# Distances of all pairs: products and penalties in one accumulation group, operations across PSUM banks

## The diff under test

The penalty is added in the accumulation group of the product: TensorE issues product and penalty of a bank one after the other, for one part at a time, after waiting for the block's `pd_pen` and for the part to be free. The clip therefore reads the raised value; a pair without an edge is clipped to `M_MAX`. Clip and minimum are one operation each for a whole part, reading across banks, in the order clip, minimum, join. On the diagonal one minimum with `own_most` replaces a product and a sum. The closing transposes, reductions and rows go in groups of four blocks.

```diff
--- before.py
+++ after.py
@@ -733,6 +733,9 @@
     return slice(SPANS[lo][0], SPANS[hi - 1][0] + SPANS[hi - 1][1])
 
 
+FOURS = [(b, min(b + 4, NBK)) for b in range(0, NBK, 4)]
+
+
@@ -745,21 +748,21 @@
         far = sb("pd_far", [P, P], BF16)
         top = sb("pd_top", [P, NP])
         lhs = sb("pd_lhs", [W66, 2, P])
-        dg = sb("pd_dg", [P, 2, P])
+        dg = sb("pd_dg", [P, 2, BANK])
         topc = sb("pd_topc", [P, 2, NBK])
         off = sb("pd_off", [P, P])
-        self_near = sb("pd_self_near", [P, P])
+        own_most = sb("pd_own_most", [P, P])
         self_least = sb("pd_self_least", [P, P])
         own_least = sb("pd_own_least", [P, 2, P])
         dn = ps("pd_dn", [P, 7, BANK])
         tp = dn[:, 2:4, :]
-        not_diag, diag_off = sem("pd_not_diag"), sem("pd_diag_off")
+        flat = dn[:, :, :].rearrange("p a b -> p (a b)")
+        not_diag = sem("pd_not_diag")
         root, added, logs = ([sem(f"pd_{x}{c}") for c in range(2)] for x in ("root", "added", "logs"))
         lhs_ready, loaded, stored, fixed, penned, leasted = (
             [sem(f"pd_{x}{s}") for s in range(2)]
             for x in ("lhs_ready", "loaded", "stored", "fixed", "penned", "leasted"))
-        prods, clipped, raised, lowered, topped = (
-            sem(f"pd_{x}") for x in ("prods", "clipped", "raised", "lowered", "topped"))
+        raised, clipped, lowered, topped = (sem(f"pd_{x}") for x in ("raised", "clipped", "lowered", "topped"))
         top_far, top_turned, top_taken, top_near, top_rooted, diag, row, row_out = (
             sem(f"pd_{x}") for x in ("top_far", "top_turned", "top_taken", "top_near", "top_rooted", "diag", "row",
                                      "row_out"))
@@ -793,7 +796,7 @@
             def _(pool):
                 def left(h, s):
 
-                    pool.wait_ge(prods, 2 * NS * h)
+                    pool.wait_ge(lowered, 4 * h + 2 * s)
                     nc.gpsimd.tensor_copy(lhs[:, s, :], k["hT"][0:W66, 1, bass.ds((2 * h + s) * P, P)])\
                       .then_inc(lhs_ready[s], 1)
 
@@ -806,30 +809,31 @@
                 def body(h, s):
                     n = 2 * h + s
                     pe.wait_ge(lhs_ready[s], h + 1)
-                    for i, (a, w) in enumerate(SPANS):
-
-                        pe.wait_ge(lowered, NS * n + i + 1)
-                        nc.tensor.matmul(dn[:, i, 0:w],
-                                         lhs[:, s, :], k["hT"][0:W66, 0, a:a + w],
-                                         start=True, stop=True).then_inc(prods, 1)
                     pe.wait_ge(penned[s], h + 1)
-                    for i, (a, w) in enumerate(SPANS):
-                        pe.wait_ge(clipped, NS * n + i + 1)
-                        nc.tensor.matmul(dn[:, i, 0:w], far[:, :], pen[:, s, a:a + w],
-                                         start=False, stop=True, skip_group_check=True).then_inc(raised, 1)
+                    for c, (lo, hi) in enumerate(PARTS):
+
+                        pe.wait_ge(lowered, 2 * n + c + 1)
+                        for i in range(lo, hi):
+                            a, w = SPANS[i]
+                            nc.tensor.matmul(dn[:, i, 0:w], lhs[:, s, :], k["hT"][0:W66, 0, a:a + w],
+                                             start=True, stop=False)
+                            nc.tensor.matmul(dn[:, i, 0:w], far[:, :], pen[:, s, a:a + w],
+                                             start=False, stop=True).then_inc(raised, 1)
                 over_blocks(pe, body)
-                pe.wait_ge(lowered, NS * (NBK + 1))
+                pe.wait_ge(lowered, 2 * (NBK + 1))
                 pe.wait_ge(topped, NBK)
-                for b in range(NBK):
-                    if b >= 2:
-                        pe.wait_ge(top_taken, b - 1)
-                    nc.tensor.transpose(tp[:, b % 2, 0:P], top[:, b * P:(b + 1) * P],
-                                        k["ident"][:, :]).then_inc(top_turned, 1)
-                for b in range(NBK):
-                    pe.wait_ge(diag, b + 1)
-                    if b >= 2:
-                        pe.wait_ge(row_out, b - 1)
-                    nc.tensor.matmul(dn[:, b % 2, 0:P], k["ones"][:, :], dg[:, b % 2, :],
+                for g, (lo, hi) in enumerate(FOURS):
+                    if g >= 2:
+                        pe.wait_ge(top_taken, g - 1)
+                    for b in range(lo, hi):
+                        last = nc.tensor.transpose(tp[:, g % 2, (b - lo) * P:(b - lo + 1) * P],
+                                                   top[:, b * P:(b + 1) * P], k["ident"][:, :])
+                    last.then_inc(top_turned, 1)
+                for g, (a, w) in enumerate(SPANS):
+                    pe.wait_ge(diag, g + 1)
+                    if g >= 2:
+                        pe.wait_ge(row_out, g - 1)
+                    nc.tensor.matmul(dn[:, g % 2, 0:w], k["ones"][:, :], dg[:, g % 2, 0:w],
                                      start=True, stop=True).then_inc(row, 1)
 
             @block.scalar
@@ -839,7 +843,7 @@
                     for c in range(2):
                         cs = columns(c)
 
-                        act.wait_ge(clipped, NS * n + PARTS[c][1])
+                        act.wait_ge(clipped, 2 * n + c + 1)
                         nc.scalar.activation(root1[:, s, cs], m[:, s, cs], ACT.Sqrt, bias=1.0).then_inc(root[c], 1)
                         act.wait_ge(root[c], 2 * n + 1)
                         nc.scalar.sqrt(m[:, s, cs], m[:, s, cs]).then_inc(root[c], 1)
@@ -864,9 +868,9 @@
                 nc.scalar.sqrt(topc[:, 0, :], topc[:, 0, :]).then_inc(top_rooted, 1)
                 act.wait_ge(top_near, 2)
                 nc.scalar.activation(topc[:, 0, :], topc[:, 1, :], ACT.Ln).then_inc(top_rooted, 1)
-                for b in range(NBK):
-                    act.wait_ge(row, b + 1)
-                    nc.scalar.copy(k["toprow"][:, b * P:(b + 1) * P], dn[:, b % 2, 0:P]).then_inc(row_out, 1)
+                for g, (a, w) in enumerate(SPANS):
+                    act.wait_ge(row, g + 1)
+                    nc.scalar.copy(k["toprow"][:, a:a + w], dn[:, g % 2, 0:w]).then_inc(row_out, 1)
 
             @block.vector
             def _(dve):
@@ -876,10 +880,9 @@
                     n = 2 * h + s
                     if not (isinstance(n, int) and n < 2):
                         dve.wait_ge(logs[c], n - 1)
-                    for i in range(*PARTS[c]):
-                        a, w = SPANS[i]
-                        dve.wait_ge(prods, NS * n + i + 1)
-                        V.tensor_scalar(m[:, s, a:a + w], dn[:, i, 0:w], M_MIN, M_MAX, ALU.max, ALU.min).then_inc(clipped, 1)
+                    cs = columns(c)
+                    dve.wait_ge(raised, NS * n + PARTS[c][1])
+                    V.tensor_scalar(m[:, s, cs], flat[:, cs], M_MIN, M_MAX, ALU.max, ALU.min).then_inc(clipped, 1)
 
                 def joined(h, s, c):
                     cs = columns(c)
@@ -892,38 +895,38 @@
                     here = bass.ds(n * P, P)
                     for c in range(2):
                         dve.wait_ge(logs[c], n + 1)
-                    V.tensor_tensor(out[:, s, here], out[:, s, here], off[:, :], ALU.mult).then_inc(diag_off, 1)
-                    dve.wait_ge(diag_off, n + 1)
-                    V.tensor_tensor(out[:, s, here], out[:, s, here], self_near[:, :], ALU.add).then_inc(fixed[s], 1)
+                    V.tensor_tensor(out[:, s, here], out[:, s, here], own_most[:, :], ALU.min).then_inc(fixed[s], 1)
 
                 def penalty(h, s):
 
                     n = 2 * h + s
                     dve.wait_ge(loaded[s], 16 * h + 16)
                     if not (isinstance(n, int) and n < 2):
-                        dve.wait_ge(raised, NS * (n - 1))
+                        dve.wait_ge(clipped, 2 * (n - 1))
                     V.tensor_scalar(pen[:, s, :], half[:, s, :], 0.0, None, ALU.is_equal).then_inc(penned[s], 1)
                     dve.wait_ge(penned[s], h + 1)
                     V.scalar_tensor_tensor(out=own_least[:, s, :], in0=pen[:, s, bass.ds(n * P, P)], scalar=BIG,
                                            in1=self_least[:, :], op0=ALU.mult, op1=ALU.add).then_inc(leasted[s], 1)
 
-                def lower(h, s):
+                def lower(h, s, c):
                     n = 2 * h + s
+                    cs = columns(c)
                     dve.wait_ge(topped, n)
-                    for i, (a, w) in enumerate(SPANS):
-                        dve.wait_ge(raised, NS * n + i + 1)
-                        V.tensor_tensor(top[:, a:a + w], top[:, a:a + w], dn[:, i, 0:w], ALU.min).then_inc(lowered, 1)
+                    V.tensor_tensor(top[:, cs], top[:, cs], flat[:, cs], ALU.min).then_inc(lowered, 1)
+
+                def own_lower(h, s):
+                    n = 2 * h + s
                     dve.wait_ge(leasted[s], h + 1)
-                    dve.wait_ge(lowered, NS * n + 2 * NS)
```

(43 more changed lines are left out.)

## What the kernel has to compute

```python
ma = (coef1[:, None] * u + coef2[:, None] * v) / den[:, None]
rn = jnp.sqrt(jnp.sum(ma * ma, axis=1))
e = -2.0 / sqrt_c0 * jnp.arctanh(jnp.clip(sqrt_c0 * rn, 1e-08, CLIP))
e_max = jax.ops.segment_max(e, row, num_segments=N)
e_max = jnp.where(jnp.isfinite(e_max), e_max, 0.0)
ex = jnp.exp(e - e_max[row])
denom = jax.ops.segment_sum(ex, row, num_segments=N)
attention = ex / (denom[row] + 1e-16)
```

## Where the time went without the edit

| what | value |
|---|---|
| median of three runs | 2952.64 us (2951.35 to 2956.76) |
| span of the profiled execution | 2949.4 us |
| busy in the span: PE, DVE, ACT, POOL | 63%, 72%, 62%, 34% |
| products of the distance blocks (L812), first and last start | 574.5 us, 912.2 us |
| first transpose of `pd_top` (L826), last copy of a row (L869) | 919.2 us, 955.7 us |

### Its profile

How to read it: one execution, slowest core, us unless ns; L and a number is a source line. 1 busy time by engine, 2 the same in 40 slices (tenths; PEclk the granted TensorE clock), 3 DMA queues, 4 the chain that set the end, 5 groups by cost and what they waited for, 6 DMA issues and landing times. The chain is left out here.

```text
span 2949.4 us, 37096 instructions
## 1 busy us (share of the span) xinstructions
PE 1851.5 (63%) x7042; PEld 1039.3 (35%) x7043; DVE 2135.1 (72%) x3760; ACT 1819.6 (62%) x2345; POOL 1009.8 (34%) x985
## 2 busy tenths in 40 slices
PE   3466665487876676378556666666666666640746
PEld 1243443333333222122234344434444344420746
DVE  4698896699996787579827677777777777756334
ACT  0077777388886444189647787888888788850010
POOL 1001010000000011032137777777777777753000
PEclk8688887577665899589867777787777777865868
DMA  2044544135443999056326666666666666640716
GB/s 88 23 167 150 181 162 174 45 139 190 172 180 124 377 371 360 1 195 230 131 84 190 191 191 194 202 198 202 193 196 201 189 197 200 202 136 18 281 66 224
DMA packets 303359, 517.07 MB, mean 175 GB/s; under 512 B 40978, under 2 KB 239458, under 8 KB 290458
## 3 DMA queue, kind: packets, MB, share of 16 engines
q1 hardware_dynamic: 269402, 421.04, 41.0%
q0 software_dynamic: 26720, 54.65, 7.8%
q10 hardware_dynamic: 7200, 40.96, 3.6%
HBM read 282.58 MB, written 236.39 MB: 176 GB/s over the span
## 5 line engine op out<-in xcount | busy, mean ns | idle before, releaser
L1814 POOL DMA_INDIRECT es_got<-w,es_idx x808 | 842.5, 1043 | 340.5 <-issue 331.6
L1950 PE MATMUL en_pv<-en_sq,avg 128*128 128x512 f32 x202 | 179.2, 984 | 349.1 <-ACT en_sq L2057 349.1
L1411 PE MATMUL acc<-src_hot,dst_hot 128*128 128x401 f16 x1008 | 229.6, 394 | 131.2 <-DVE src_hot L1383 101.9
L1383 DVE TENSOR_SCALAR src_hot<-iota,col_key 128x400 f16<-128x400 f16 x1008 | 248.9, 327 | 0.0
L812 PE MATMUL pd_dn<-hT,pd_lhs 66*128 66x512 f32 (+1 forms) x350 | 211.8, 778 | 32.8 <-DVE pd_top L915 27.5
L1411 PEld LDWEIGHTS acc<-src_hot,dst_hot 128*128 128x128 f16 x1008 | 148.8, 150 | 212.2 <-issue 192.1
L2085 ACT COPY es_rows<-es_rp 128x512 f32<-128x512 f32 x202 | 118.2, 585 | 150.9 <-PE es_rp L1932 148.6
L2014 DVE TENSOR_TENSOR es_lg<-es_dn,es_w2p 128x512 f32<-128x512 f32 x101 | 69.5, 688 | 188.7 <-PE es_w2p L1906 184.0
L1068 PE MATMUL ns_acc<-ns_w,ns_val 128*65 128x512 f32 (+1 forms) x350 | 160.2, 609 | 66.7 <-DVE ns_w L1028 66.7
L1950 PEld LDWEIGHTS en_pv<-en_sq,avg 128*128 128x128 f32 x202 | 40.3, 249 | 368.1 <-issue 355.1
L1068 PE MATMUL ss_acc<-ss_w,ss_val 128*65 128x512 f32 (+1 forms) x350 | 146.0, 564 | 37.3 <-DVE ss_w L1619 24.6
(11 more groups left out here) (500 smaller groups left out, 4668.7 us busy)
## 6 DMA issues: line engine op xcount, KB each, us to landing
rows<-es_rows SPq DMA_DIRECT2D x202, 256.0 KB, 2.7
counts_part<-cbuf SPq DMA_DIRECT2D x50, 800.0 KB, 3.7
near<-pd_out SPq DMA_DIRECT2D x25, 1600.0 KB, 6.2
ns_near<-near SPq DMA_DIRECT2D x25, 1600.0 KB, 9.8
ns_cnt<-counts_part SPq DMA_DIRECT2D x25, 1600.0 KB, 6.7
ss_cnt<-counts_part SPq DMA_DIRECT2D x25, 1600.0 KB, 6.7
n_ct<-turned ACTq DMA_DIRECT2D x50, 800.0 KB, 6.1
lg_plane<-es_lg SPq DMA_DIRECT2D x101, 256.0 KB
```

The lines of the kernel that those rows point to most:

```text
L1383: TS(src_hot[:, s, i, 0:PART].unsqueeze(1), k["iota16"][:, 0:PART].unsqueeze(1), k["col_key"][:, bass.ds(BATCH * b + i, 1)], None, ALU.is_ ...
L1411: last = nc.tensor.matmul(flat[:, bass.ds(places[i], PART + 1)], dst_hot[:, s, :, i], src_hot[:, s, i, 0:PART + 1], start=False, stop=Fals ...
L1814: pool.indirect_dma_start(got[:, s, t, half * 2 * F:(half + 1) * 2 * F], None, d["w23"], bass.IndirectOffsetOnAxis(ap=idx[:, s, half, t:t ...
L1950: nc.tensor.matmul(pv[:, :], avg[:, :], sq[:, :], start=True, stop=True).then_inc(var, 1)
```

## Forecast, written ahead of the run

VectorE was taken as the limit before, then left waiting for products that wait for its penalty: 2952.6 + 111 (4.4 us more a block) - 8 (closing rows and transposes) = 3055 us, range 2990 to 3105 us.

## Measured

Change in run time: +6.1%.

| | time |
|---|---|
| before | 2953.4 us (median of 4 runs) |
| after | 3133.3 us (median of 4 runs, 3128.7 to 3136.6) |
| ratio | 1.0613, 95% interval 1.0595 to 1.0631 |
| profiled executions, spans | 2949.4 us before, 3134.9 us after |

What follows compares the result with a forecast made beforehand.

Steps and rivals of the forecast that it cites:

- products that wait for the end of VectorE's step: In each block, products wait for the penalty, VectorE's last work; VectorE then idles 3.4 us (full clock) or 6.7 us (half).
- ten fewer starts and one operation less on the diagonal: In VectorE's work per block: fewer clip and minimum starts save 0.6 us, one operation instead of two 0.3 us.
- its other figure, 27 us: VectorE's own work falls to about 12.4 us a block, which alone would be worth 27 us over 25 blocks.
- The closing rows: Behind the blocks: the rows' copies and waits, with the transposes ahead of them, give back about 8 us.
- The first step that failed: the clock: On TensorE in the blocks: the first part runs mostly, not always, at half clock, giving a mean block of 18.2 us.
- 15.5 us at full clock: Length of one block after the change if TensorE runs at full clock, with VectorE idle 3.4 us for products and additions.
- 20.3 us at half: Length of one block after the change at half clock: VectorE idles 6.7 us, and the second part comes another 1.6 us late.
- the long wait ahead of the products: On TensorE at each block's start: given as why the first part runs mostly at half clock, within the 18.2 us mean.
- The second step that failed: a load was left out of the sum: In VectorE's step: the forecast block of about 20.3 us at half clock named no wait for loaded counts.
- waits of 6.7 and 1.6 us: At half clock per block: VectorE idles 6.7 us for the first three banks, and the second part comes 1.6 us late.

## Looking back

### Why the prediction was right in direction and cause, and too small

**The main cause: products that wait for the end of VectorE's step.** The change made the penalty part of the product's own group, so TensorE must have the penalty before the first product. VectorE makes it as the last operation of a step, and its first operation of the next needs the first three products. The two engines, which overlapped before, now alternate. The prediction said this, and two runs show it. With nothing but that wait moved ahead of the products in the kernel before, the time rises from 2949.7 to 3065.5 us. With the penalty made early in the step and its loads issued ahead, and all else of the change kept, the kernel takes 2968.3 us, 0.8% above before instead of 6.1%: about 158 of the 181 us go with the order. In that last kernel the loads were moved together with the penalty, so their share was not measured by itself.

**What the change saves was sized about right, and was off the path.** The prediction named 0.9 us a block for ten fewer starts and one operation less on the diagonal, which is 22.5 us over 25 blocks (its other figure, 27 us, does not follow from these terms). VectorE's busy time fell by about 21 us in the blocks and by 4.6 us in the closing rows. It bought nothing, since VectorE became an engine that waits. The closing rows were put at -8 us and gave -10.5 us (44.2 to 33.7 us between the last product's start and the next stage).

**The first step that failed: the clock.** The prediction took a mean of 18.2 us for a block, between 15.5 us at full clock and 20.3 us at half, and a total of 3055 us. Measured are 21.75 us and 3133.3 us. The difference of 3.55 us, over 25 blocks, is 89 us, more than the 78 us missed. A mean of 18.2 us takes a little over half of the blocks at half clock; but every 100 us of the stage shows a granted clock of 0.50, that is 1.2 GHz, in all blocks. By the prediction's own figures that is 2.1 us a block.

Its reason, the long wait ahead of the products, is not the whole cause either. In the kernel before, the clock went from half (0.50 in 10.75 us of gapless fp32 products, and 0.50 in the seven bf16 products behind them) to full (1.00) right after seven bf16 products in a row. The change puts each bf16 product between fp32 ones. The Trainium skill, page "TensorE: Matmul & The Clock Gate", Part 1, says that the gate follows how busy the engine has recently been. By that alone, filling the gap should have helped; but with the gap filled by fp32 products TensorE was busy 99.6 of 100 us and the clock stayed at 0.50 (3186.4 us), while bf16 products in the same place raised it to between 0.75 and 0.81 (3091.9 us). Here the measurement decides: for these fp32 products being busy was not enough. The two fillings differ in the type and in the rows that they use (66 and 128), and no run separates these. Three or four bf16 products in a row did not raise the clock (0.50, with the penalty made early). And idle time may matter beside the kind of work: with only the wait moved in the kernel before, seven bf16 products in a row were followed by 5 us of idle time, and the fp32 products behind it ran at 0.50.

**The second step that failed: a load was left out of the sum.** 1.45 us a block are missing even against the prediction's figure for half clock. About 1.0 us is VectorE waiting for the counts (22.3 us of waits in 22 blocks). Their load is issued behind a store that waits for the diagonal, and took 7.5 us to land; the new order puts the diagonal behind the first part's minimum and join, so that the step ends 6.4 us after the issue, where it had 9.1 us before. The remainder of about 0.4 us is in the prediction's own addition: its terms for half clock, 12.4 us of VectorE's work and waits of 6.7 and 1.6 us, add up to 20.7 and not to 20.3 us, and the block shown measured 20.75 us without the load.

The load also hides a part of what a faster clock could give. With the bf16 filling, a block that starts at full clock took 18.5 us, where 15.5 us were forecast: VectorE waited 2.76 us for the counts. So with the clock exactly as the prediction mixed it, a block would still have taken about 20.3 us instead of 18.2 (an estimate from 21.75 and 18.5 us). Neither step alone accounts for the miss.

**The rivals.** That operations across banks are slow in themselves fell: the 1536-column clip takes 1.76 us and the 1664-column one 1.89 us, no more than the joins of that size on SBUF (1.75 and 1.89 us). That the clip waits for three banks at once is a small part: with one clip for each bank the kernel took 3094.9 us in one run, 38 us less, of which 11 us lie ahead of the blocks and about 27 us in them. What remains of 0.8% with the early penalty is, by its trace, a round through VectorE and ScalarE that the new order of clip, minimum and join lengthened to 14.63 us a block against 13.73; no run tested this.

### What to carry to other kernels

Before an operand joins an accumulation group, look where its producer stands in its engine's program: if it comes last in a step and the group's reader comes first in the next, the engines alternate; here a wait of 8 us a block stood against a saving of 0.9 us of VectorE's work. Move the producer (and the load behind it) early in the step first, and then look for the next round, through whichever engine is nearly as busy. And do not carry a mean granted clock over a change that reorders TensorE's work; read from the windows what stood just before each rise, and what followed it.

### What the runs showed of the hardware

- The granted clock did not follow TensorE's busy share. fp32 products at 99.6 of 100 us busy stayed at 0.50; three or four bf16 products in a row between fp32 products, at 93.8 of 100 us busy, stayed at 0.50 too; 28 bf16 products in a row for each block gave 0.75 to 0.81; and in the kernel before the clock stood at 1.00 right behind seven bf16 products in a row, while it stayed at 0.50 when 5 us of idle time followed seven such products. What in the work decides, and whether fp32 products of another shape would do, was not tried.
- GpSimd's copy of 66 x 128 fp32 (0.29 us before) takes 1.76 us after, when it falls into VectorE's join of two tensors in SBUF. The timeline of the kernel after shows both end within 0.2 us of each other:

```profile
789.25 1.89 DVE L890 TENSOR_TENSOR pd_m<-pd_m,pd_root 128x1664 f32<-128x1664 f32 x1
789.52 1.77 POOL L800 COPY pd_lhs<-hT 66x128 f32 x1 [19.94 <-DVE pd_top L915]
```

  The Trainium skill, page "GPSIMD Engine Reference", Key points, says that GpSimd shares its SBUF interfaces with VectorE and contends with VectorE instructions of two SBUF inputs; the trace agrees. It cost nothing here: the copy is done by 791.3 us, ahead even of the next block's products at 793.76 us, and it is wanted only by the block after that.
